# VectorE adds the position table to the embeddings, six weight tiles get their low parts by accumulating DMAs, and the start is reordered

### What is the reference?

```python
h = concat([cls, patchify(x) @ W.T + b]) + pos_enc     # 16 x 37 x 256
h = h + attention(layernorm(h))                        # rotary queries and keys, wq wk wv wo
n = layernorm(h)
w = top-2 weights of softmax(n @ gate_w.T)             # 8 experts of rank 16
act[e] = silu(n @ w_gate.T + 2 * lora1[e](n)) * (n @ w_up.T + 2 * lora3[e](n))
h = h + sum_e w[e] * (act[e] @ w_down.T + 2 * lora2[e](act[e]))
```

### What was edited?

- VectorE adds the table to each group in PSUM and writes the residual (`add_places`); the twelve table matmuls are gone. Layer norm reads that residual. ScalarE's copies of the residual are gone.
- The constants travel as the tail of the `front` tensor, behind its six pieces instead of after the second.
- The first part's layer norms, scores and softmax go group by group; the second part's embedding is ordered by group and placed elsewhere between the first part's steps; its first two groups are transposed before the others.
- The low parts of the query and key weights move from VectorE to GpSimd.
- For expert tiles 1 to 6, ScalarE writes the negated high part and an accumulating DMA, issued by GpSimd, adds the weights from device memory onto it; VectorE no longer computes these low parts. Several high parts are made later on ScalarE.
- Five matmuls of zeros instead of nine. Small reorderings at the first part's weights and at the end (`low_out` goes by piece, then by output half).

```diff
-WARM_UP = 9
+WARM_UP = 5
...
+DMA_LOW = (1, 2, 3, 4, 5, 6)
...
-                if k == 1:
-                    sp.dma_start(cst1[:], const1).then_inc(ld_const1, 16)
+            sp.dma_start(cst1[:], front[:, KX * FRONT:]).then_inc(ld_const1, 16)
...
+            def qk_w_lo(s):
+                pool.wait_ge(qkw_hi[s], 1)
+                at = slice(s * KD * 2 * P, (s + 1) * KD * 2 * P)
+                nc.gpsimd.tensor_tensor(qkw[1][:, at], qkw_raw[:, at], as_f32(qkw[0][:, at]),
+                                        ALU.subtract).then_inc(qkw_lo[s], 1)
+            def tile_low(t):
+
+                pool.wait_ge(t_neg[t], 1)
+                nc.gpsimd.dma_start(ffn_lo[t][:], ffn_w[:, t, :], accum_op=ALU.add).then_inc(t_lo[t], 16)
...
+            for s in range(2):
+                qk_w_lo(s)
+            rotated_queries(0)
             rest_w_lo()
-            rotated_queries(0)
-            inv_std("b0", 0, GROUPS[0])
-            inv_std("a1", 0, GROUPS[1])
+            for g in range(GROUPS[0]):
+                inv_std("b0", g, g + 1)
+            for t in range(1, 3):
+                tile_low(t)
+            inv_std("a1", 0, 2)
+            tile_low(3)
+            inv_std("a1", 2, GROUPS[1])
             for n in range(NS - 1):
-                if n == 2:
-                    rotated_queries(1)
-                elif n == 5:
+                if n == 5:
                     inv_std("b1", 0, GROUPS[1])
                 weigh_second(n)
                 mix(n)
                 if n == 1:
+                    tile_low(4)
                     second_mask(0)
+                elif n == 2:
+                    tile_low(5)
+                    rotated_queries(1)
+                elif n == 3:
+                    tile_low(6)
...
+            def tile_negated(t):
+
+                act.wait_ge(t_hi[t], 1)
+                nc.scalar.activation(ffn_lo[t][:], ffn_raw[t][:], ACT.Copy, scale=-1.0).then_inc(t_neg[t], 1)
...
-            qk_w_hi(0)
+            for s in range(2):
+                qk_w_hi(s)
+            vo_hi_part()
+            apart_copy()
             xT_hi_part("a0")
-            qk_w_hi(1)
-            vo_hi_part()
             rest_w_hi()
             tile_hi(0)
             v_copy(0)
+            exp_scores(0)
             tile_hi(1)
-            exp_scores(0)
-            for t in range(2, 7):
-                tile_hi(t)
+            tile_negated(1)
+            tile_hi(2)
+            tile_negated(2)
             xT_hi_part("b0")
             act.wait_ge(s_warm, 1)
             nc.scalar.activation(warm[:], zeros[:, 0:1], ACT.Silu).then_inc(s_warm, 1)
+            tile_hi(3)
             ranks_hi_part(0)
+            tile_negated(3)
             mask_copy(0)
             gap_to_tanh(0)
+            normalise_embedded(0)
+            normalise_embedded(1)
             silu(0, 0)
             silu(0, 1)
             act_hi_part(0)
-            tile_hi(7)
+            tile_hi(4)
             silu(1, 0)
+            silu(1, 1)
             weight_copy(0)
-            silu(1, 1)
-            normalise(1, 0)
-            normalise(1, 1)
+            scale_resid(0)
...
-            scale_resid(0)
             act_hi_part(2)
             mix_hi_part(1)
+            tile_hi(5)
+            tile_negated(5)
             for n in range(3, NS):
                 silu(n, 0)
+                if n == 3:
+                    tile_hi(6)
+                    tile_negated(6)
...
+            def add_places(h, g):
+                r = group_rows(h, g)
+                dve.wait_ge(s_table, 1)
+                dve.wait_ge(tok_mm[h], g + 1 if h == 0 else (g // 2 + 1) * 2)
+                nc.vector.tensor_tensor(resid[h][0:r, g, :], tok_psum(h, g), table[0:r, :], ALU.add).then_inc(resid_ready[h], 1)
...
-                dve.wait_ge(tok_mm[h], g + 1 if h == 0 else (g // 2 + 1) * 2)
-                nc.vector.bn_stats(stats[s][0:r, g, :], tok_psum(h, g)).then_inc(stats_ready[s], 1)
+                dve.wait_ge(resid_ready[h], g + 1)
...
+            nc.vector.tensor_tensor(table[:], cst1[0:GR, C_PLACE:C_IMAGE], cst1[0:GR, C_IMAGE:C_FIRST],
+                                    ALU.add).then_inc(s_table, 1)
...
-            dve.wait_ge(table_hi, 1)
-            nc.vector.tensor_tensor(table_r[1][0:GR, :], table_sum[:], as_f32(table_r[0][0:GR, :]),
-                                    ALU.subtract).then_inc(table_lo, 1)
             for g in range(GROUPS[0]):
+                add_places(0, g)
                 embedded_stats(0, g)
                 aggregate("a0", g)
                 spread_of("a0", g, g + 1)
             for g in range(GROUPS[0]):
-                shift_of(0, g, g + 1)
-            qk_w_lo(0)
+                normalise("a0", g)
+            vo_lo_part()
-            qk_w_lo(1)
-            vo_lo_part()
...
+            for g in range(GROUPS[0]):
+                first_top_scores(g)
+            tile_lo(0, (0,))
             copy_probsT(0)
             inv_sums(0)
-            tile_lo(1, (2,))
-            tile_lo(2, (0,))
-            add_attention(0, range(GROUPS[0] + 1))
-            tile_lo(2, (1,))
-            normalise(0)
-            tile_lo(2, (2,))
+            add_attention(0, 0)
+            attended_stats(0, 0)
+            add_attention(0, 1)
+            aggregate("b0", 0)
+            attended_stats(0, 1)
+            spread_of("b0", 0, 1)
+            aggregate("b0", 1)
+            spread_of("b0", 1, 2)
+            for g in range(GROUPS[0]):
+                normalise("b0", g)
+            tile_lo(0, (1, 2))
+            add_places(1, 0)
+            embedded_stats(1, 0)
             xT_lo_part("b0")
-            tile_lo(3, (0,))
+            add_places(1, 1)
+            embedded_stats(1, 1)
+            for g in range(2):
+                aggregate("a1", g)
+            spread_of("a1", 0, 2)
             logits_of(0)
             choose(0)
             ranks_lo_part(0)
+            shift_rows()
             score_gap(0)
             slot_inputs(0, 0)
             slot_inputs(0, 1)
             gated(0, 0)
+            add_places(1, 2)
+            weigh(0)
+            embedded_stats(1, 2)
+            gated(0, 1)
...
-            def embedding(h, k, groups):
-                if h == 0:
+            def embedding_first(g, tiles):
+
+                for k in tiles:
                     pe.wait_ge(ld_front[k], 16)
-                elif k in X1_PIECES:
-                    pe.wait_ge(ld_x1[X1_PIECES.index(k)], 16)
-                if h and k == 0 and groups[0] < 2:
-
-                    pe.wait_ge(resid_ready[0], GROUPS[0])
-                    pe.wait_ge(xnorm_ready["a0"], GROUPS[0])
-                for g in groups:
-
-                    nc.tensor.matmul(tok_psum(h, g), patches_of(h, k, g), embed_of(k),
-                                     start=k == 0 and (h == 0 or g % 2 == 0), stop=False, skip_group_check=h == 1)
-
-            def embedding_end(h, tiles, groups):
-
-                pe.wait_ge(s_ident, 1)
-                pe.wait_ge(table_lo, 1)
-                for g in groups:
-                    r = group_rows(h, g)
-                    for part in table_r:
-                        nc.tensor.matmul(tok_psum(h, g), ident_r[0:r, 0:r], part[0:r, :], start=False, stop=False,
-                                         skip_group_check=h == 1)
-                    for k in tiles:
-                        if h == 0 and g == 0:
-                            pe.wait_ge(ld_front[k], 16)
-                        last = nc.tensor.matmul(tok_psum(h, g), patches_of(h, k, g), embed_of(k), start=False,
-                                                stop=k == KX - 1, skip_group_check=h == 1)
-                    last.then_inc(tok_mm[h], 1)
+                    last = nc.tensor.matmul(tok_psum(0, g), patches_of(0, k, g), embed_of(k), start=k == 0, stop=k == KX - 1)
+                if KX - 1 in tiles:
+                    last.then_inc(tok_mm[0], 1)
+
+            def embedding(g, tiles):
+
+                for k in tiles:
+                    if k in X1_PIECES:
+                        pe.wait_ge(ld_x1[X1_PIECES.index(k)], 16)
+                    if g == 0 and k == 0:
+
+                        pe.wait_ge(resid_ready[0], GROUPS[0])
+
+                    last = nc.tensor.matmul(tok_psum(1, g), patches_of(1, k, g), embed_of(k), start=k == 0 and g % 2 == 0,
+                                            stop=k == KX - 1, skip_group_check=True)
+                if KX - 1 in tiles:
+                    last.then_inc(tok_mm[1], 1)
...
-                    pe.wait_ge(t_lo[t], LO_CHUNKS)
+                    pe.wait_ge(t_lo[t], 16 if t in DMA_LOW else LO_CHUNKS)
...
+
             pe.wait_ge(s_zeros, 1)
             keep_warm(WARM_UP)
             for k in range(LATE):
-                embedding(0, k, range(GROUPS[0]))
-            embedding_end(0, range(LATE, KX), range(GROUPS[0]))
+                for g in range(GROUPS[0]):
+                    embedding_first(g, (k,))
+            for g in range(GROUPS[0]):
```

(224 more changed lines are left out.)

101 lines of the change are left out of this document (41 added, 60 removed).

### Where does the old version spend its time?

One profiled execution on the slowest core, in us unless ns is written; L12 is line 12 of the kernel. 1 busy time (PEld: TensorE's weight loads), 2 busy tenths in 40 slices (PEclk: granted clock), 3 DMA queues, 4 the chain that ended last, 5 costly groups with the idle time before them and its releaser, 6 DMA issues. The chain is left out here.

```text
span 145.8 us, 2549 instructions
## 1 busy us (share of the span) xinstructions
PE 141.1 (97%) x929; PEld 126.4 (87%) x929; DVE 92.3 (63%) x244; ACT 60.9 (42%) x141; POOL 36.7 (25%) x53
## 2 busy tenths in 40 slices
PE   6999999999999999999999999999999999999992
PEld 2687896598799899997999999889899999999981
DVE  0204998879888899839996999626143432224662
ACT  4106948862558422674125333257222315143300
POOL 1003340200067451212063021075050513405000
PEclk9999999999999999999999999999999999999999
DMA  5999999100000000000000000000010000000002
GB/s 145 331 375 416 421 410 410 58 0 0 4 0 2 0 4 0 0 0 4 0 2 0 0 4 0 0 2 4 0 49 13 0 0 4 0 0 0 2 0 104
DMA packets 3884, 10.09 MB, mean 69 GB/s; under 512 B 416, under 2 KB 1952, under 8 KB 3872
## 3 DMA queue, kind: packets, MB, share of 16 engines
q1 hardware_dynamic: 3872, 9.93, 18.0%
HBM read 9.32 MB, written 0.61 MB: 68 GB/s over the span
## 5 line engine op out<-in xcount | busy, mean ns | idle before, releaser
L796 DVE TENSOR_TENSOR act_ring<-bank,act_ring 128x222 f32<-128x222 f32 (+1 forms) x32 | 14.8, 462 | 30.8 <-PE bank L996 28.3
L496 ACT ACTIVATE act_ring<-bank 128x222 f32<-128x222 f32 (+1 forms) x32 | 13.3, 416 | 39.4 <-PE bank L996 37.2
L363 POOL TENSOR_TENSOR act_ring<-act_ring,weight 128x222 f32<-128x222 f32 (+1 forms) x15 | 14.9, 996 | 50.4 <-DVE act_ring L796 43.1
L994 PE MATMUL bank<-xT_hi,ffn_hi 128*128 128x222 f32 (+1 forms) x64 | 20.4, 319 | 0.2 <-ACT act_ring L496 0.2
L994 PE MATMUL bank<-slot_r_hi,ffn_hi 128*128 128x222 f32 (+1 forms) x64 | 20.1, 314 | 0.1
L995 PE MATMUL bank<-slot_r_lo,ffn_hi 128*128 128x222 f32 (+1 forms) x64 | 19.4, 303 | 0.0
L995 PE MATMUL bank<-xT_lo,ffn_hi 128*128 128x222 f32 (+1 forms) x64 | 19.4, 303 | 0.0
L996 PE MATMUL bank<-xT_hi,ffn_lo 128*128 128x222 f32 (+1 forms) x64 | 19.4, 303 | 0.0
L996 PE MATMUL bank<-slot_r_hi,ffn_lo 128*128 128x222 f32 (+1 forms) x64 | 19.3, 302 | 0.0
L994 PE MATMUL bank<-mixr_hi,ffn_hi 128*128 128x222 f32 (+1 forms) x48 | 14.8, 309 | 0.0
L995 PE MATMUL bank<-mixr_lo,ffn_hi 128*128 128x222 f32 (+1 forms) x48 | 14.6, 304 | 0.0
(11 more groups left out here) (163 smaller groups left out, 302.2 us busy)
## 6 DMA issues: line engine op xcount, KB each, us to landing
ffn_raw<-ffn_w SPq DMA_DIRECT2D x8, 576.0 KB, 12.2
front_sb<-front SPq DMA_DIRECT2D x6, 239.0 KB, 4.6
x_sb<-x SPq DMA_DIRECT2D x1, 555.0 KB, 7.6
valout<-value_w SPq DMA_DIRECT2D x1, 512.0 KB, 5.8
qkw_raw<-qk_w SPq DMA_DIRECT2D x2, 256.0 KB, 6.0
rest<-rest_w SPq DMA_DIRECT2D x1, 392.0 KB, 8.1
x_sb<-x SPq DMA_DIRECT2D x1, 370.0 KB, 6.8
out<-yT SPq DMA_DIRECT2D x2, 185.0 KB, 1.9
```

Of the source, the lines that this page charges most:

```text
L363: nc.gpsimd.tensor_tensor(at, at, weight[h][:, 1, :], ALU.mult).then_inc(act2w, 1)
L496: nc.scalar.activation(act_ring[:, n % 2, slot, 0:TOK[n // FT]], up_bank(n, 0), ACT.Silu).then_inc((silu1, silu2)[slot], 1)
L796: nc.vector.tensor_tensor(at, up_bank(n, 1), at, ALU.mult).then_inc((act1, act2)[slot], 1)
L994: nc.tensor.matmul(dst, w[0], x[0], start=start, stop=False, skip_group_check=open_bank)
```

### How fast was the old version?

| what | value |
|---|---|
| time, median of 3 runs | 146.64 us (146.46 to 147.02) |
| the profiled execution's own time | 147.58 us |
| its span | 145.8 us |
| TensorE matmul busy | 141.1 us (97%), 929 matmuls |
| VectorE busy | 92.3 us (63%) |
| ScalarE busy | 60.9 us (42%) |
| GpSimd busy | 36.7 us (25%) |
| granted TensorE clock | 1.00 of the span |

### What happened to the run time?

About level: a run takes 0.49% less time than it did.

The changed kernel takes 146.09 us (median of 20 runs, lowest 145.59) against 147.01 us for the kernel before on the same chips. The ratio is 0.9951 with a 95% interval of 0.993 to 0.9971. By the ratio that is 0.7 us faster, where 2.4 us were forecast. (One run of the changed kernel and two of the kernel before were disturbed and are not in the ratio.)

What follows compares the result with a forecast made beforehand. The prediction took TensorE to bound the kernel, busy 141.1 us of 145.8 us. Table matmuls 1.9 plus early start 1.0 minus new waits 0.5 gave 2.4 us faster, 144.2 us, range 142.5 to 147.0.

Steps and rivals of the forecast that it cites:

- I allow 0.5 us of new waits on TensorE: In TensorE's queue: 0.5 us lost to new waits, from ScalarE's six negating passes and GpSimd's query-weight low parts.
- VectorE's relief: Work taken off VectorE: claimed to be off TensorE's path, with no size in the sum.
- The early start: Start of TensorE's queue: five fillers end near 3.3 us, embedding begins up to 1.7 us earlier, 1.0 us kept.
- both losses: At the first embeddings: front pieces must have landed, and matmuls may run as slowly as fillers; no separate size.
- the 1.5 to 3 us that were estimated: Loads at the start: the constants, behind four more pieces, land 1.5 to 3 us later.
- little over 1 us: First layer norm: it can't start before the constants land, so its chain ends only this much earlier.
- The table's matmuls: Twelve matmuls leave TensorE's queue in both parts: six pairs worth 1.4 to 2.5 us, taken as 1.9 us.
- The way to the other side that was named: Before the expert steps: slow accumulating DMAs or late GpSimd make TensorE wait 3 to 4 us, 147.5 us; slower 0.17.

Runs made afterwards that it cites:

- The first wait alone: Changed kernel plus one wait: GpSimd starts the query and key weights' low parts only after VectorE wrote both groups' first layer norm; 144.73 us, ratio 0.9841.

### Why was the prediction wrong?

The forecast was 144.2 us, 2.4 us faster. Measured were 146.09 us; by the ratio of 0.9951 that is 0.7 us faster. The time lies inside the range of 142.5 to 147.0 us, but the sum was more than three times the gain.

**The step that failed** is "I allow 0.5 us of new waits on TensorE". In the profile TensorE got 3.1 us of them: 2.1 us for results of VectorE and 1.0 us for the value weights (that last one varies: with five fillers the other profiles have between none and 0.6 us of it). The main cause is that GpSimd, which the change set to work at the same moment, held VectorE up on the first part's chain. The low parts of the query and key weights had moved to GpSimd, and the normalising of the second group had moved from ScalarE to VectorE, which reads the residual in SBUF. The two met, and VectorE's instruction took 2.57 us instead of 0.40 us. A little later the two additions for the rotated keys met GpSimd's low parts of the router's weights, which the change had put behind GpSimd's additions for the queries: 0.94 and 0.91 us instead of 0.39 and 0.38 us. With two added waits on GpSimd that only keep the pairs apart, the kernel took 143.49 us, ratio 0.9765, 2.7 us faster than the changed kernel by the ratios. The first wait alone brought 1.6 us of that (ratio 0.9841), and putting the query and key low parts back on VectorE 2.0 us (0.9812; the intervals of the two overlap). So keeping the engines apart gave back 2.7 us. The prediction named GpSimd's low parts among the sources of new waits, but allowed 0.5 us for all of them, and called VectorE's relief off TensorE's path; it did not ask which instructions of the two engines would run side by side.

The Trainium skill, in "SBUF — State Buffer", section "Who interferes with whom", has the rule: VectorE and GpSimd share one pair of SBUF ports as an exclusive lock; `tensor_scalar` can take the pair, and `tensor_tensor` with both inputs in SBUF contends with GpSimd's reads. The traces agree, with 2.57 against 0.40 us for the one and 0.94 against 0.39 us for the other, and VectorE's `tensor_tensor` instructions with one operand in PSUM kept their 0.68 us beside GpSimd. The runs show that running side by side costs this time; that the shared ports are the reason is what the Trainium skill states.

**The early start was mis-sized.** Five fillers (matmuls of zeros) for nine were to bring 1.0 us. The embedding did start 1.57 us earlier, but little of it was kept: with both collisions removed, nine fillers instead of five gave a ratio of 0.9779 against 0.9765, 0.2 us that the intervals don't separate. Its first matmuls ran slower (about 0.31 us against 0.22 us for each instruction) and TensorE then waited 0.60 us for a piece of the front. The forecast had named both losses; the size it kept was too large. The constants landed 2.9 us later than before (8.98 against 6.04 us), at the upper end of the 1.5 to 3 us that were estimated. With the collision removed the first layer norm ended 0.9 us earlier than before (13.34 against 14.20 us), near the "little over 1 us" that was forecast, but that is luck: with nine fillers it ended no later (13.05 us; one profile of each), so taking fillers out did not bring it.

**The table's matmuls** are gone as counted, twelve of them. What they were worth was not measured by itself. With both collisions removed the kernel is 3.4 us faster than before; less 0.2 us for the fillers and 0.6 us for the reordering below, some 2.6 us are left for the table and everything else that changed, which leaves room for the 1.9 us forecast but does not show it.

**A term was missing.** The sum had none for the reordering in the second part's second expert step. With that reordering alone undone the kernel took 146.85 us, ratio 0.9993 (0.9973 to 1.0013): it is worth 0.6 us, nearly all of the gain that was measured. There ScalarE used to sit 1.8 us waiting for GpSimd's mix while a SiLU that TensorE needed stood behind it in its queue.

**The way to the other side that was named did not come.** The accumulating DMAs landed in 5.9 us, half of the plain load's 12.2 us, and TensorE waited for none of them; they ran when the plain loads were done, so the two times are not a like comparison. Without them and without ScalarE's negating passes (the low parts of six tiles left out) the kernel was no faster than the changed one (146.72 us, ratio 0.9985).

So the removed work was real, the collisions took it back in the first 22 us, and what was left in the measurement is mostly the late reordering.

### What carries over to other kernels?

When work moves to GpSimd, list what VectorE runs in that stretch: an instruction of VectorE with all its operands in SBUF can be held for the whole length of GpSimd's, and the price then stands on VectorE's chain, not on GpSimd's. The sign in a trace is one instruction with two durations, the long one ending just after GpSimd's; a wait added on GpSimd tests it in one line, and can be the cure. Only the chain that TensorE waits for counts: late in the changed kernel another subtraction of VectorE took 1.33 us beside GpSimd instead of 0.53 us, and TensorE did not wait for it. When TensorE is given a shorter queue at a start that hangs on loads, ask what lands when, since fillers that are removed may only turn into slower matmuls and waits.

### What did the runs show of the hardware?

- VectorE's held instruction was not let in between GpSimd's two: it lasted 2.57 us beside a pair of 2.48 us that followed each other, though the second had not begun when it was issued. The Trainium skill, in "SBUF — State Buffer", section "Who interferes with whom", has whoever issues first hold the pair for that whole instruction while the other blocks; here VectorE was blocked through two, and the measurement decides. The key additions were let in after one GpSimd instruction each (0.94 and 0.91 us).
- GpSimd was hardly held up by these meetings: its two query and key low parts took 2.48 us beside the held instruction and 2.51 us where the added wait kept them apart, the router's 1.56 us against 1.42 us.
- In the profile of the kernel without the low parts of six tiles a gap of 1.93 us in TensorE's work at the start was followed by a granted clock of 0.50, that is 1.2 GHz, from about 17 to 20 us; the query and key products then took 4.47 us instead of 2.85 us. After the gap of 1.3 us in the changed kernel's profile the clock stayed at 1.00.
- An accumulating DMA of 576 KB landed in 5.9 us (median of six, 5.7 to 8.4), and its issue took GpSimd 0.9 to 1.2 us.
